# First image loads on two other queues, an SBUF copy in halves, embedding before edge counts, and a last fold over unadded rows

## The diff under test

The first pair's images are issued by ACT (parts 0 to 2) and GpSimd (parts 3 to 5) in place of ACT and SP; the second pair's parts 3 to 5 go to GpSimd too. The shifted copy is issued as two transfers with a semaphore each, and the first four pixel copies wait for the first alone. For the first pair ACT issues the copy before it biases the positions. On PE the embedding of the first pair stands ahead of the edge counts, the counts for near edges run always, and the branch stands behind them, with only the far case inside it. The last pass's tables have other slots. The very last fold sums the accumulator and the last three gated rows on PE, so GpSimd leaves out three additions, and it writes to another bank. GpSimd's `hbeta` addition of the first pair waits until the first normalization is applied.

```diff
+UNADDED = 3
+HALF_ROWS = 16 * GRID * PATCH
...
-LAST_GRAPH = GRAPH
-LAST_ATTENTION = ATTENTION
-LAST_FINAL_0 = FINAL_0
-LAST_FINAL_1 = FINAL_1
+LAST_GRAPH = (
+    ("embed", "pe", 0, 3), ("embed", "pe", 1, 8), ("node_copy", "dve", 0, 7), ("aggregate", "pe", 0, 13),
...
+    ("tokens", "pe", 0, 55), ("tokens_copy", "dve", 0, 60),
+)
+LAST_ATTENTION = (
+    ("ln_sum", "dve", 0, -2), ("ln_sub", "dve", 0, -2), ("ln_square", "act", 0, 4), ("ln_var", "dve", 0, 3),
...
+    ("ln_rstd", "pool", 2, 33), ("ln_apply", "dve", 2, 37), ("x2_hi", "dve", 0, 38), ("x2_lo", "dve", 0, 38),
+    ("x2_turn", "pe", 0, 42), ("x2_copy", "act", 0, 43), ("logits", "pe", 0, 43), ("top2_sum", "dve", 0, 44),
+    ("top2_a", "dve", 0, 44), ("top2_b", "dve", 0, 44), ("top2_exp", "act", 0, 50), ("top2_c", "dve", 0, 46),
+    ("top2_d", "dve", 0, 50), ("gates_turn", "pe", 0, 51), ("gates_copy", "act", 0, 56),
+    ("hbeta", "pool", 0, 23),
+)
+LAST_FINAL_0 = (
...
+    ("f_add", "dve", 1, 36), ("fold", "pe", 2, 51), ("f_add", "dve", 2, 52), ("f_square", "act", 0, 39),
...
+)
+LAST_FINAL_1 = (
...
+)
...
+        def image_loaded(q, p):
+            if isinstance(p, int) and p < 2:
+                q.wait_ge(s_xpool, 16 * CH * (p + 1))
+                q.wait_ge(sems["x_in"], 16 * CH * (p + 1))
+            else:
+                after(q, "x_in", p, 0)
...
         def shift_image(q, p):
             n = GRID * GRID * PATCH
-            after(q, "x_in", p + 1, 0)
+            image_loaded(q, p)
             flat_x = xt[:].rearrange("p i w -> p (i w)")
-            q.dma_start(flat_x[KE // 2:KE, 0:n - RUN], flat_x[0:KE // 2, RUN:n]).then_inc(sems["x_shift"], 16)
+            for h, (n0, n1) in enumerate(((0, HALF_ROWS), (HALF_ROWS, n - RUN))):
+                q.dma_start(flat_x[KE // 2:KE, n0:n1], flat_x[0:KE // 2, n0 + RUN:n1 + RUN]
+                            ).then_inc(sems[f"x_shift_{h}"], 16)
...
# SP
-            for part in range(3):
-                load_image_part(sp, 0, part)
...
# PE: fold_embedding() stands in line, then
+            pe.wait_ge(s_fold, 2)
+            embed(0, 0)
+            embed(0, 1)
+            for j in range(EC):
+                if j == EC // 2:
+                    spread_roots()
+                pe.wait_ge(s_src, j + 1)
+                for t in range(NB - 1):
+                    m = count(near_count(t), t, j, *window(t), first=t % 3 == 0)
+            m.then_inc(s_cnt, NB - 1)
+            pe.wait_ge(s_posx, 2)
+            for j in range(EC):
+                m = count(near_count(NB - 1), NB - 1, j, *window(NB - 1))
+            m.then_inc(s_cnt, 1)
             pe.wait_ge(s_far, 1)
             far_pe = pe.value_load(far[0:1, 0:1], min_val=0, max_val=1)
             with pe.If(far_pe):
-                fold_embedding()
-                spread_roots()
-                pe.wait_ge(s_src, EC)
-                pe.wait_ge(s_posx, 2)
                 for q in range(2 * NB):
...
-            with pe.Else():
-                fold_embedding()
-                for j in range(EC):
...
-            pe.wait_ge(s_fold, 2)
-            embed(0, 0)
-            embed(0, 1)
...
+            def fold_unadded(p, g):
+                after(pe, "gates_ready", p, 1)
+                after(pe, "added", p, 7 * (g + 1) - UNADDED)
+                for k in range(UNADDED + 1):
+                    if k:
+                        after(pe, "gated", p, UNITS - UNADDED + k)
+                    rows_in = tmp[:, (7 * (g + 1) - UNADDED + k) % TMPS] if k else acc[:, g % 2]
+                    for c in range(4):
+                        m = mm(F[0:TOK, 0, D * c:D * (c + 1)], rows_in[:, TOK * c:TOK * (c + 1)], fold2[:],
+                               start=(k == 0 and c == 0), stop=(k == UNADDED), skip_group_check=True)
+                m.then_inc(sems["fold_ps"], 1)
...
# ACT
             act.wait_ge(s_const, 32)
-            for part in range(3, 6):
+            for part in range(CH):
                 load_image_part(act, 0, part)
+            shift_image(act, 0)
             act.wait_ge(s_wemb, 16 * 9)
             act.activation(pos, pos, ACT.Identity, bias=bemb[0:D]).then_inc(s_posb, 1)
...
             act.copy(wemb[:].rearrange("p w d -> p (w d)"), F[0:KE, 1, :]).then_inc(s_fold, 1)
-            shift_image(act, 0)
...
+            for k in range(2 * RUN):
+                pixels(0, k)
             act.wait_ge(s_dinv_ps, 1)
             act.copy(dinv[:, 0:4 * TB], F[0:TB, 2, 0:4 * TB]).then_inc(s_dinv, 1)
             act.copy(dinv[:, 4 * TB:], F[0:TB, 3, 0:3 * TB]).then_inc(s_dinv, 1)
-            for k in range(2 * RUN):
-                pixels(0, k)
...
# GpSimd
+            for part in range(CH, 2 * CH):
+                load_image_part(pool, 0, part, s_xpool)
...
             tt(dsrc[:], degc[:], mhalf[0:TB, 0:NB], ALU.pow).then_inc(s_dsrc, 1)
+            after(pool, "pixels", 0, 2 * RUN)
+            for part in range(CH, 2 * CH):
+                load_image_part(pool, 1, part, s_xpool)
...
+                        if p == 0:
+                            after(pool, "normed", p, 1)
                         tt(flat(hb[:]), flat(hL[:]), rows(ba_b[:], 2 * NC), ALU.add).then_inc(sems["hbeta"], 1)
...
-                    if ep:
+                    if ep and not (p == PAIRS - 1 and u >= UNITS - UNADDED):
```

More of the change, by code:

```diff
@@ L95 @@
     ("top2_a", "dve", 0, 46), ("top2_b", "dve", 0, 50), ("top2_exp", "act", 0, 54), ("top2_c", "dve", 0, 54),
-    ("top2_d", "dve", 0, 58), ("gates_turn", "pe", 0, 61), ("gates_copy", "act", 0, 63),
+    ("top2_d", "dve", 0, 58), ("gates_turn", "pe", 0, 62), ("gates_copy", "act", 0, 63),
     ("hbeta", "pool", 0, 12),
@@ L129 @@
 )
-LAST_GRAPH = GRAPH
-LAST_ATTENTION = ATTENTION
-LAST_FINAL_0 = FINAL_0
-LAST_FINAL_1 = FINAL_1
+LAST_GRAPH = (
+    ("embed", "pe", 0, 3), ("embed", "pe", 1, 8), ("node_copy", "dve", 0, 7), ("aggregate", "pe", 0, 13),
+    ("graph_relu", "act", 0, 19), ("node_mix", "pe", 1, 25), ("node_copy", "act", 1, 31),
+    ("aggregate", "pe", 1, 32), ("graph_relu", "act", 1, 33), ("node_mix", "pe", 2, 36),
+    ("node_copy", "act", 2, 38), ("aggregate", "pe", 2, 42), ("graph_relu", "act", 2, 51),
+    ("tokens", "pe", 0, 55), ("tokens_copy", "dve", 0, 60),
+)
@@ new lines @@
+LAST_ATTENTION = (
+    ("ln_sum", "dve", 0, -2), ("ln_sub", "dve", 0, -2), ("ln_square", "act", 0, 4), ("ln_var", "dve", 0, 3),
+    ("ln_rstd", "pool", 0, 2), ("ln_apply", "dve", 0, 7), ("x1_turn", "pe", 0, 12), ("x1_copy", "act", 0, 12),
+    ("keys", "pe", 0, 12), ("keys_max", "dve", 0, 11), ("keys_exp", "act", 0, 15), ("keys_turn", "pe", 0, 15),
+    ("keys_copy", "dve", 0, 14), ("kx", "pe", 0, 17), ("kx_copy", "dve", 0, 14), ("kq", "pe", 0, 17),
+    ("kq_mask", "dve", 0, 14), ("vkq", "pe", 0, 17), ("vkq_copy", "dve", 0, 14), ("heads", "pe", 0, 18),
+    ("heads_copy", "dve", 0, 15), ("heads_copy", "act", 1, 20), ("heads_turn", "pe", 0, 21),
+    ("heads_turned", "act", 0, 23), ("attn_out", "pe", 0, 24), ("attn_bias", "dve", 0, 23),
+    ("ln_square", "act", 1, 27), ("ln_var", "dve", 1, 26), ("ln_rstd", "pool", 1, 25),
+    ("res_gamma", "dve", 0, 27), ("ln_apply", "dve", 1, 34), ("res_beta", "dve", 0, 34),
+    ("ln_sum", "dve", 2, 34), ("ln_sub", "dve", 2, 34), ("ln_square", "act", 2, 36), ("ln_var", "dve", 2, 34),
+    ("ln_rstd", "pool", 2, 33), ("ln_apply", "dve", 2, 37), ("x2_hi", "dve", 0, 38), ("x2_lo", "dve", 0, 38),
[4 more added lines that the diff above has]
+)
@@ new lines @@
+LAST_FINAL_0 = (
+    ("f_beta", "pool", 0, 17), ("fold", "pe", 0, 21), ("f_add", "dve", 0, 21), ("fold", "pe", 1, 36),
+    ("f_add", "dve", 1, 36), ("fold", "pe", 2, 51), ("f_add", "dve", 2, 52), ("f_square", "act", 0, 39),
+    ("f_var", "dve", 0, 52), ("f_rstd", "pool", 0, 52), ("f_gamma", "dve", 0, 53), ("f_apply", "dve", 0, 55),
+    ("f_residual", "dve", 0, 56),
+)
+LAST_FINAL_1 = (
+    ("fold", "pe", 3, 4), ("f_add", "dve", 3, 4), ("f_square", "act", 1, 7), ("f_var", "dve", 1, 7),
+    ("f_rstd", "pool", 1, 6), ("f_gamma", "dve", 1, 13), ("f_apply", "dve", 1, 23),
+    ("f_residual", "dve", 1, 24),
+)
@@ L356, in build @@
         s_fold2 = sem("fold_matrix_set")
+        s_xpool = sem("image_parts_by_pool")
         counts = {
-            "x_in": 96, "x_shift": 16, "pixels": 2 * RUN, "txt_in": 32, "embedded": 2, "mixed": 4, "nodes": 6,
+            "x_in": 96, "x_shift_0": 16, "x_shift_1": 16, "pixels": 2 * RUN, "txt_in": 32, "embedded": 2, "mixed": 4, "nodes": 6,
             "aggregated": 6, "graph": 6, "tokens_ps": 2, "tokens": 3, "stat": 7, "centred": 2, "squared": 3,
@@ L399, in bank16, with load_image_part @@
             return F[:, i, :].bitcast(F16)
-        def load_image_part(q, p, part):
+        def load_image_part(q, p, part, landed=None):
             b, c = part // CH, part % CH
@@ L405, in load_image_part @@
             r = PATCH * part
-            q.dma_start(xt[r:r + PATCH], src[c]).then_inc(sems["x_in"], 16)
+            q.dma_start(xt[r:r + PATCH], src[c]).then_inc(landed or sems["x_in"], 16)
```

(40 more changed lines are left out.)

## The program it belongs to

```python
p = x.reshape(B, 3, 28, 8, 28, 8).transpose(0, 2, 4, 1, 3, 5).reshape(B, 784, 192)
h = p @ W_embed + b_embed + sin_positional_encoding(784, 64)
deg = zeros(784).at[dst].add(1.0) + 1.0
dinv = deg ** -0.5
for i in range(3):                                  # graph convolution over edge_index
    hw = h @ W_gcn[i]
    agg = (hw / deg).at[:, dst].add(hw[:, src] * dinv[src] * dinv[dst])
    h = relu(agg + b_gcn[i])
h = concat([h @ W_out + b_out, txt], axis=1)        # 816 rows of 64 for each image
h = h + attention(layernorm(h))                     # 8 heads, linear attention, its own layernorm
h = h + moe(layernorm(h))                           # 16 experts of width 128, top 2, layernorm after
```

## Where the time went without the edit

| | |
|---|---|
| median of 3 runs | 837.22 us (833.59 to 842.91) |
| profiled execution | 833.59 us, span 831.8 us |
| PE busy | 717.1 us (86%) |
| DVE busy | 546.3 us (66%) |
| ACT busy | 455.9 us (55%) |
| GpSimd (POOL) busy | 408.6 us (49%) |
| chain that ended last | PE 49%, DVE 19%, issue 11%, POOL 8%, DMA 6%, ACT 5% |
| granted clock of PE, mean | 0.952 of full |

### One profiled run, no edit

The page is one execution under the profiler, slowest core; times in us unless marked ns, Lnnn a source line. Parts: engine busy times, 40 slices in busy tenths (PEclk is TensorE's granted clock), DMA queues, the critical chain, the costliest instruction groups (busy, mean ns, idle before and its releaser), DMA issues.

```text
span 831.8 us, 17526 instructions
## 1 busy us (share of the span) xinstructions
PE 717.1 (86%) x6770; PEld 526.7 (63%) x6770; DVE 546.3 (66%) x905; ACT 455.9 (55%) x794; POOL 408.6 (49%) x312
## 2 busy tenths in 40 slices
PE   5694774999999999999999989999999979886993
PEld 3584663776667666776577657766677646554562
DVE  6345356447875878578856886578757885786654
ACT  1043434446755676556755695467555745554672
POOL 2001111357456655555546754665465557655765
PEclk9699795899999999999999999999999999989997
DMA  5835350765157623763188517762422232223550
GB/s 79 138 39 86 37 82 1 145 112 146 46 126 122 140 82 97 120 140 93 38 154 124 134 45 140 113 151 62 116 71 82 84 94 85 84 74 90 129 149 20
DMA packets 54979, 80.45 MB, mean 97 GB/s; under 512 B 25874, under 2 KB 38058, under 8 KB 54506
## 3 DMA queue, kind: packets, MB, share of 16 engines
q1 hardware_dynamic: 54050, 77.22, 43.9%
q10 hardware_dynamic: 840, 2.01, 1.5%
HBM read 65.39 MB, written 4.18 MB: 84 GB/s over the span
## 4 chain that ended last, share of the span: by engine, by line
PE 49%; DVE 19%; issue 11%; POOL 8%; DMA 6%; ACT 5%; SPq 1%; POOLq 0%; DVEq 0%; ACTq 0%
PE expert_ps L809 13%; PE expert_ps L839 11%; PE front L580 5%; POOL st L1346 4%; PE front L705 4%; DVE shared L1295 3%; POOL shared L1360 3%; DMA xt<-in_x 2%; PE expert_ps L852 2%; ACT shared L959 2%; DVE shared L1174 2%; PE front L739 2%; PE front L688 2%; DVE shared L1243 2%; PE front L751 2%
## 5 line engine op out<-in xcount | busy, mean ns | idle before, releaser
L959 ACT ACTIVATE shared<-expert_ps,b1s 128x408 f32<-128x408 f32 x512 | 286.0, 599 | 149.0 <-PE expert_ps L809 145.4
L1360 POOL TENSOR_TENSOR shared<-shared 128x408 f32<-128x408 f32 x224 | 260.5, 1163 | 214.6 <-DVE shared L1295 203.8
L809 PE MATMUL expert_ps<-shared 128*64 128x408 f16 x2048 | 245.5, 348 | 17.7 <-ACT shared L959 16.3
L839 PE MATMUL expert_ps<-shared,w2s 128*64 128x204 f32 x2048 | 225.5, 343 | 7.2 <-DVE shared L1295 4.3
L1295 DVE SCALAR_TENSOR_TENSOR shared<-expert_ps,b2p,shared 128x408 f32<-128x408 f32 x256 | 160.5, 638 | 67.4 <-PE expert_ps L839 35.7
L839 PEld LDWEIGHTS expert_ps<-shared,w2s 128*64 128x64 f32 x2048 | 144.9, 140 | 54.6 <-DVE shared L1295 12.4
L1346 POOL TENSOR_TENSOR st<-st,mhalf 102x16 f32<-102x16 f32 x24 | 77.1, 3212 | 177.9 <-DVE st L1131 177.9
L809 PEld LDWEIGHTS expert_ps<-shared 128*64 128x64 f16 x2048 | 95.4, 111 | 98.4 <-ACT shared L959 55.3
L705 PE MATMUL front<-adj,shared 112*128 112x168 f32 (+2 forms) x384 | 55.2, 297 | 9.2 <-ACT shared L911 8.3
L705 PEld LDWEIGHTS front<-adj,shared 112*128 112x128 f32 x384 | 51.5, 190 | 16.1 <-issue 16.1
L1174 DVE TENSOR_TENSOR shared<-shared,st 102x1024 f32<-102x1024 f32 x24 | 44.6, 1859 | 25.9 <-POOL st L1346 25.9
(11 more groups left out here) (186 smaller groups left out, 799.5 us busy)
## 6 DMA issues: line engine op xcount, KB each, us to landing
shared<-gates_d SPq DMA_DIRECT2D x256, 204.0 KB, 3.8
xt<-in_x SPq DMA_DIRECT2D x45, 196.0 KB
xt<-xt SPq DMA_DIRECT2D x7, 1175.2 KB, 10.0
out<-alone SPq DMA_DIRECT2D x16, 204.0 KB
xt<-xt ACTq DMA_DIRECT2D x1, 1175.2 KB, 9.6
gates_d<-shared SPq DMA_DIRECT2D x8, 102.0 KB, 2.2
xt<-in_x ACTq DMA_DIRECT2D x3, 196.0 KB
shared<-in_L_ffn_w SPq DMA_DIRECT2D x1, 512.0 KB, 6.0
```

Source lines behind the costliest of these rows:

```text
L809: m = mm(Z[r, n % 2, 0:GROUP], w1s[:, part, e, r], x2T[:, par, g // 2, GROUP * (g % 2):GROUP * (g % 2 + 1)], start=(part == 0), stop=(part ...
L839: m = mm(O[D * e:D * (e + 1), turn % 2, r], w2s[:, 2 * ep + e, :], hid[:, (n - 1 + e) % 4, r], start=True, stop=True)
L959: act.activation(hid[:, n % 4, :], Z[:, n % 2, 0:GROUP], ACT.Relu, bias=b1s[:, n % EXPERTS:n % EXPERTS + 1]).then_inc(sems["hidden"], 1)
L1360: tt(acc[:, g % 2], acc[:, g % 2], tmp[:, (7 * g + ep) % TMPS], ALU.add).then_inc(sems["added"], 1)
```

## Measured

The kernel now needs 1.1% more time.

| | before | changed |
|---|---|---|
| median of 12 runs | 835.89 us (833.18 to 843.0) | 846.36 us (842.25 to 849.43) |
| ratio to before | | 1.0113, 95% interval 1.0084 to 1.0142 |
| profiled execution, span | 833.59 us, 831.8 us | 846.05 us, 844.2 us |

The account below looks back on a forecast made before the run. PE was taken to bound the kernel, waiting on chains of other engines through the edge setup and last two passes. From 835.89 us, +1 - 2.1 - 2 - 3 - 3 = -9.1 us; forecast 828 us, range 819 to 838.

Parts of the forecast that it names:

- The setup: Edge setup on PE: images land near 25 us, 33 us from there to the first aggregation at about 58, +1 us.
- one way to a slower kernel: Images land near 35 us, not 25; counts queue behind the embedding on PE: +10 us, about 839 us; chance slower 0.08.
- The first normalization: First attention: normalization took 3.37 us beside GpSimd's addition, the later one 1.24; ordering the two gives 2.1 us.
- The third pair's pixels: First attention, ACT: pixel copies waited 2.47 us for the copy inside SBUF; halves and earlier start remove about 2 us.
- The last fold: PE's 3.00 us wait for GpSimd's additions goes; only four matmuls remain behind the last gated row: about 3 us gained.
- The last attention: Before the last pass PE is busy 21.25 of 28 us; earlier gates recover perhaps 3 us of the 6.75 idle.

## Afterwards

### Why the prediction was wrong

The kernel was forecast at 828 us, about 1% faster; it took 846.36 us, 1.1% slower. Term by term, by the traces:

**The setup: forecast +1 us, measured +12.1 at the first aggregation and +15.6 at the third. This is the step that failed, and the main cause of the outcome.** The forecast had the images land near 25 us, and that held: ScalarE could issue the copy inside SBUF at 24.09. It allowed 33 us from there to the first aggregation; it took 45.3. That figure was built on 28.3 us of the kernel before, in which TensorE ran from the fold to the aggregation with no long wait (0.92 us at the most) and mostly at full clock (1.00 from 35.2 us on). These begin at 28.96, the end of the pause at the branch (where TensorE skips the count of far edges), so the figure has no pause in it, as if moving the branch removed it. No run shows that; the changed kernel shows 5.98 us of it behind the counts. Of the 12.3 us over, 6.0 are that pause at its new place, 3.1 the embedding, most of it at half clock, 2.7 ScalarE's table load and position bias behind the wait for the images, which the forecast put at nothing, and 0.5 the pixels.

- The pause was moved, not removed. Before, TensorE stood 10.43 us at the branch, the last part of a branch instruction of 13.72 us, while the first images were on their way, and its counts, which need no image, then covered the wait for the pixels. Behind the counts nothing covers it: 5.98 us, with a branch instruction of 6.01. Without the far case behind the counts the pause vanished, the third aggregation came 6.4 us earlier, and the kernel took 839.75 us, 0.3% over before.
- The embedding in front of the counts made TensorE wait 5.19 us for the pixels, with 13 us of counts, which need no pixels, queued behind. The fold ahead of both waited 5.43 us for the position bias, which ScalarE could reach only behind the images.
- TensorE ran long stretches at the lower clock, 20.3 to 44.1 and 64.7 to 78.2 us: the embedding took 9.51 us instead of 6.34, the first aggregation 4.39 instead of 2.33, the first mix 3.33 instead of 1.78. The last two make up the 3.5 us lost between first and third aggregation. They are not shown to come from the pause: without the branch the clock fell at 64.4 us all the same, and they took 3.73 and 3.31.

Neither edit alone undoes this. With the counts put first alone, the counts started 14.6 us earlier but the jump behind them then fell into the image loads of the next pair and paused TensorE 9.36 us; the third aggregation gained 1.5 us and the time stayed at 845.18 us. With both (and the gates written ahead of a store in one pass) the third aggregation came 10.6 us earlier and the kernel took 830.64 us, a ratio of 0.9942 to before (0.9888 to 0.9996). Of the 15.6 us some 5 remain even then: a 4.20 us pause at the next branch, and a slow first aggregation.

That the pause is a fetch of code, delayed by other transfers, is an estimate that rests on three measurements. One packet (0.02 MB) on the instruction queue moves in each of these branches (two in the one of 9.57 us), and none where the branch is gone. With no other transfer in flight (the next pair's image loads held back until the branch is passed) the branch takes 3.46 us instead of 6.01, and with image loads in flight 9.57, and 13.72 before. And its length goes with the packet: this starts 1.1 us into the branch when no other transfer is in flight, 3.6 in the changed kernel and 10.3 before, and the branch ends 1.4 to 2.0 us behind the packet in every trace.

The forecast named one way to a slower kernel: images landing near 35 us, with counts queued behind the embedding. The queue was right, its reason wrong: the images came in time.

**The first normalization: forecast 2.1 us gained, measured 2.1** (from 15.6 us behind to 13.5 across it; with GpSimd's addition moved behind it, the instruction took 1.23 us instead of 3.37). Before, GpSimd's addition started at 83.27 us, beside the normalization at 83.33; the normalizations at 117.20 and 129.73, with GpSimd idle, took 1.23 us. The addition itself took 2.35 us in both kernels. So the two side by side cost VectorE 2.1 us here; what slows it no run shows.

**The third pair's pixels: forecast 2 us, measured 1.2** between the first attention and the first expert matmul; the wait on the copy fell only from 2.47 to 1.91 us. The copy in halves gave its 2 us, with 7.3 us from the copy's issue to the first pixels instead of 9.5; but that pair's load started no earlier (5.0 us behind the first turn of the attention in both kernels) and took 0.9 us longer, from its issue to the copy's (23.1 instead of 22.2).

**The last fold: forecast 3 us, measured 1.6 to 1.7.** The wait for GpSimd's additions is gone, but the fold has four times the matmuls (32 in the trace, 3.09 us), and most of them, not a few, still stood behind the last gated row: the addition on VectorE waits 2.31 us for them.

**The last attention: forecast 3 us gained, measured 1.9 us lost.** The gates were ready 4.1 us earlier against the pass they belong to, but on SyncE's list their write stands behind the store of the pair before, which waits for the closing layernorm: it left 3.6 us after they were ready and landed in 4.8 us instead of 2.2. VectorE waited 6.09 us for the spread gates, after 5.03 before. With the write ahead of the store that wait was gone; the last pair's first gating was still 2.0 us further behind than the passes ahead of it, but its last gating stood where they stood (2.7 us behind the kernel before). With the old tables put back one trace lost 2.4 us there, so the worth of the tables by themselves is not settled.

The terms measured add up to the loss at the last addition, 15.6 - 2.1 - 1.2 + 1.9 - 1.7 = 12.5 us, as they must, being differences along one timeline; the spans differ by 12.4. Three of the predicted gains were real, two of them smaller than forecast, and the setup outweighed them.

### What to carry to other kernels

A pause can overlap with another wait, as the 10.43 us before did with the images on their way (what they cost there no run shows, as none took them out of the kernel before); before moving it, ask what covers it at the new place, and count a branch that is still taken as a cost there, 5.98 us here. Look for the branch instruction itself in the trace: its own time (here 3.46 to 13.72 us) holds the pause. Keep work that needs no input ahead of work that waits for a transfer, since an engine's list is in order: here 13 us of counts stood behind a wait of 5.19. And look up the granted clock behind a new wait: the embedding, most of it at 0.50 here, took 9.51 us instead of 6.34. A result that is ready earlier is worth nothing until each queue on its way is free: look at what stands ahead of its write.

### What was not expected of the hardware

- A jump over code that isn't executed took TensorE's branch instruction 3.46 us with no other transfer in flight, 6.01 with a copy inside SBUF in flight, 9.57 with image loads in flight and 13.72 in the kernel before; most branches of these kernels take 0.2 to 0.4 us. One packet of 0.02 MB on the instruction queue moved in each but the one of 9.57 us, where two did. What differed was mainly the time until the packet started (1.1, 3.6, 4.5 and 10.3 us); behind the packet's end the branch lasted 1.4 to 2.0 us.
- A smaller branch, the one at the first aggregation, took 3.62 us in one trace, with a packet on the instruction queue in it, and paused TensorE 4.20 us; in the changed kernel the same branch took 0.24 us. Why the two differ was not tested.
- The same 16 matmuls of the first aggregation took 2.33 us at full clock and 4.39 at a granted clock of 0.50. Where the pause ahead of them was gone they still took 3.73: they started at 63.63 us, and the clock fell to 0.50 at 64.4.
- A small write of gates issued right behind a store took 4.8 us to land, and 2.2 us where it was issued ahead of the store.
